# Building the count matrix of the first edge layer from one 128-edge tile per pair of nodes

## The diff under test

The count matrix is now built from pairs of nodes, four pairs to a group. For every pair the setup finds where its edges begin, to the nearest 32 edges, and gathers a window of 128 edges from there out of a table of packed edge words that it has written to DRAM (two series of 25 indirect gathers); edges of other nodes in the window get a low key that matches nothing. The keys of all pairs lie in SBUF as bf16 before the layer begins. In the layer VectorE makes the one-hots of a chunk's eight pairs with two comparisons, 8x128 and 8x98 wide, and TensorE does one product of 98 columns for each pair, into every fourth pair of columns of the group's bank. Tiles of a pair with too many edges for its window, or of edges that are not sorted, go through a loop as before.

```diff
+PAIR = 2
+PPG = GD // PAIR
+PPC = PPG * GPR // NB
+PW = NT * PAIR
+PCOLS = -(-(NP // PAIR) // P)
+PSPAN = PCOLS * P
...
+            key_both = sbuf(l0, "key_both", [P, 2, PSPAN], BF16)
+            rest_lo = sbuf(l0, "rest_lo", [P, COLS])
+            rest_hi = sbuf(l0, "rest_hi", [P, COLS])
+            rest_dst = sbuf(l0, "rest_dst", [P, BLOCKS * P])
+            group_at = sbuf(l0, "group_at", [P, GROUPS])
             iota_lo = sbuf(l0, "iota_lo", [P, P], BF16)
-            iota_hi = sbuf(l0, "iota_hi", [P, GW], F16)
+            iota_hi = sbuf(l0, "iota_hi", [P, PW], BF16)
+            iota_pair = sbuf(l0, "iota_pair", [P, PPG])
...
+                    sp.wait_ge(s_rows_t, -(-BLOCKS // 2))
+                    for k in range(MPT):
+                        at = (k * TABLE * P - k * MARK) * 2
+                        sp.dma_start(flat_table[at:at + BLOCKS * P * P * 2].rearrange("(b p e) -> p b e", p=P, e=2 * P),
+                                     rows_t[:, :, :, :].rearrange("p b e w -> p b (e w)").bitcast(BF16)).then_inc(s_table, 16)
...
+                    for k in range(PCOLS):
+                        pool.indirect_dma_start(
+                            marks[:, k, :].bitcast(F32), None, flat_marks[0:(ROUNDS + 1) * MPR].rearrange("(r d) -> r d", d=MPR),
+                            bass.IndirectOffsetOnAxis(ap=round_of[:, k:k + 1], axis=0)).then_inc(s_marks_in, 16)
+                    pool.wait_ge(s_table, 16 * (MPT + 1))
+                    pool.wait_ge(s_window, 1)
+                    for k in range(PCOLS):
+                        pool.indirect_dma_start(
+                            edges_of[:, k, :, :].rearrange("p e w -> p (e w)").bitcast(BF16), None,
+                            flat_table[0:(MPT * TABLE - 2) * 2 * P].rearrange("(r c) -> r c", c=2 * P),
+                            bass.IndirectOffsetOnAxis(ap=window[:, k:k + 1], axis=0)).then_inc(s_edges[k // BATCH], 16)
...
+                    dve.wait_ge(s_cols, 16)
+                    nc.vector.tensor_scalar(a_bit, dst_cols[:, :], 1, 8, ALU.bitwise_and, ALU.logical_shift_left).then_inc(s_word, 1)
+                    dve.wait_ge(s_word, 1)
...
+                    dve.wait_ge(s_marks_in, 16 * PCOLS)
+                    nc.vector.tensor_tensor(behind, marks, pairs(MPR), ALU.is_lt).then_inc(s_below, 1)
+                    dve.wait_ge(s_below, 2)
+                    nc.vector.tensor_reduce(in_round[:, :], behind, AXX, ALU.add).then_inc(s_below, 1)
+                    dve.wait_ge(s_below, 3)
+                    dve.wait_ge(s_round, 1)
+                    nc.vector.scalar_tensor_tensor(mark[:, :], round_of[:, :], float(MPR), in_round[:, :],
+                                                   ALU.mult, ALU.add).then_inc(s_mark, 1)
...
-                    for k in range(GPR):
-                        nc.vector.tensor_scalar(hit[:, :], tiles_hi[:, :], edge_lo[:, k:k + 1], None,
-                                                ALU.is_ge).then_inc(s_hit, 1)
-                        dve.wait_ge(s_hit, 4 * k + 1)
-                        nc.vector.scalar_tensor_tensor(hit[:, :], tiles_lo[:, :], edge_hi[:, k:k + 1], hit[:, :],
-                                                       ALU.is_le, ALU.mult).then_inc(s_hit, 1)
-                        dve.wait_ge(s_hit, 4 * k + 2)
-                        for to, weight_of in ((glast, up), (gfirst, down)):
-                            nc.vector.tensor_tensor(scratch_t[:, :], hit[:, :], weight_of[:, :], ALU.mult).then_inc(s_hit, 1)
-                            dve.wait_ge(s_hit, 4 * k + (3 if to is glast else 4))
-                            nc.vector.tensor_reduce(to[:, k:k + 1], scratch_t[:, :], AXX, ALU.max).then_inc(s_hits, 1)
-                            dve.wait_ge(s_hits, 2 * k + (1 if to is glast else 2))
...
+                    for i, ks in enumerate(batches):
+                        both_ks = slice(ks[0], ks[-1] + 1)
+                        dve.wait_ge(s_edges[i], 16 * len(ks))
+                        nc.vector.tensor_scalar(low_of[:, both_ks, :], edges_of[:, both_ks, :, 0], 2 * P - 1, None,
+                                                ALU.bitwise_and).then_inc(s_part, 1)
+                        dve.wait_ge(s_part, i + 1)
+                        nc.vector.tensor_tensor(pair_hi[:, both_ks, :], edges_of[:, both_ks, :, 0], low_of[:, both_ks, :],
+                                                ALU.subtract).then_inc(s_pair, 1)
+                        for k in ks:
+                            nc.vector.scalar_tensor_tensor(pair_lo[:, k, :], edges_of[:, k, :, 1], pair_at[:, k:k + 1],
+                                                           low_of[:, k, :], ALU.is_equal, ALU.mult).then_inc(s_pair, 1)
...
-            def make_lows(size, key, lo_hot):
-                return nc.vector.tensor_tensor(lo_hot, iota_lo[:, :].unsqueeze(1).to_broadcast([P, size, P]),
-                                               key[:, :, 0:1].to_broadcast([P, size, P]), ALU.is_equal)
-
-            def make_high(key, hi_hot):
-                return nc.vector.tensor_scalar(hi_hot, iota_hi[:, :], key[:, 1:2], None, ALU.is_equal)
-
-            def group_keys(at, size, g, key):
-                return nc.vector.tensor_tensor(key, keys[:, bass.ds(at, size), :],
-                                               group_at[:, bass.ds(g, 1), :].to_broadcast([P, size, 2]),
-                                               ALU.subtract)
-
-            def take_keys(dve, s, g, k, first, key):
-                dve.wait_ge(s["made"], g + 1)
-                group_keys(first, PAIRS, g, key[:, k % 2, :, :]).then_inc(s["keyed"], 1)
-
-            def group_vector(dve, s, r, t, g, k, first, more_tiles, key, lo_hot, hi_hot):
-                half = k % 2
-                dve.wait_ge(s["keyed"], g + 1)
-                dve.wait_ge(s["taken"], g + 1)
-                make_lows(PAIRS, key[:, half, :, :], lo_hot[:, half * PAIRS:(half + 1) * PAIRS, :])
-                for j in range(PAIRS):
-                    last = make_high(key[:, half, j, :], hi_hot[:, half * PAIRS + j, :])
-                last.then_inc(s["made"], 1)
+            def pair_tiles(st, tag):
+                return {n: sbuf(st, f"{tag}_{n}", shape, dt) for n, shape, dt in (
+                    ("lo_hot", [P, 2, PPC, P], BF16), ("hi_hot", [P, 2, PPC, PW], BF16), ("key", [P, 1 + PPG], F32),
+                    ("rest_lo_hot", [P, PPG, P], BF16), ("rest_hi_hot", [P, PW], BF16))}
+
+            PAIR_SEMS = ("taken", "made", "flushed", "y_keyed", "y_made", "y_taken")
+
+            def make_pairs(dve, s, n, half, at, u):
+
+                dve.wait_ge(s["taken"], n * 2 + 2)
+                nc.vector.tensor_tensor(u["lo_hot"][:, half, :, :], iota_lo[:, :].unsqueeze(1).to_broadcast([P, PPC, P]),
+                                        key_both[:, 0, bass.ds(at, PPC)].unsqueeze(2).to_broadcast([P, PPC, P]), ALU.is_equal)
+                nc.vector.tensor_tensor(u["hi_hot"][:, half, :, :], iota_hi[:, :].unsqueeze(1).to_broadcast([P, PPC, PW]),
+                                        key_both[:, 1, bass.ds(at, PPC)].unsqueeze(2).to_broadcast([P, PPC, PW]),
+                                        ALU.is_equal).then_inc(s["made"], 1)
+
+            def make_rest(dve, s, r, t, o, k, more_tiles, u):
+
                 with dve.If(more_tiles > 0):
-                    dve.reg_mov(t, first + PAIRS)
+                    dve.load([t], record[0:1, bass.ds(o, 1), 0:1, k:k + 1].rearrange("a b c d -> a (b c d)"))
                     with dve.Fori(0, more_tiles):
                         n = dve.snap(r, min_val=0, max_val=1 << 24)
                         tile = dve.snap(t, min_val=0, max_val=COLS - 1)
-                        group_keys(tile, 1, g, key[:, 2, 0:1, :]).then_inc(s["y_keyed"], 1)
-                        dve.wait_ge(s["y_keyed"], n + 1)
-                        make_lows(1, key[:, 2, 0:1, :], lo_hot[:, 2 * PAIRS:2 * PAIRS + 1, :])
-                        make_high(key[:, 2, 0, :], hi_hot[:, 2 * PAIRS, :]).then_inc(s["y_made"], 1)
+                        nc.vector.tensor_scalar(u["key"][:, 0:1], rest_dst[:, bass.ds(tile, 1)], group_at[:, bass.ds(o * GPR + k, 1)],
+                                                None, ALU.subtract).then_inc(s["y_keyed"], 1)
+                        dve.wait_ge(s["y_keyed"], n * 2 + 1)
+                        nc.vector.tensor_scalar(u["key"][:, 1:1 + PPG], iota_pair[:, :], u["key"][:, 0:1],
+                                                rest_lo[:, bass.ds(tile, 1)], ALU.is_equal, ALU.mult).then_inc(s["y_keyed"], 1)
+                        dve.wait_ge(s["y_keyed"], n * 2 + 2)
+                        nc.vector.tensor_tensor(u["rest_lo_hot"][:, :, :], iota_lo[:, :].unsqueeze(1).to_broadcast([P, PPG, P]),
+                                                u["key"][:, 1:1 + PPG].unsqueeze(2).to_broadcast([P, PPG, P]), ALU.is_equal)
```

(118 more changed lines are left out.)

325 lines of the change are left out of this document (211 added, 114 removed).

## What the kernel has to compute

```python
def _L0_gnn_ref(h, weight, gate_weight, norm, src, dst, rel_type):
    h_all = jnp.einsum('nd,rdf->nrf', h, weight)
    gate_all = jnp.einsum('nd,rdo->nro', h, gate_weight)[..., 0]
    msg = h_all[src, rel_type] * norm
    gate = jax.nn.sigmoid(gate_all[src, rel_type])[:, None]
    msg = msg * gate
    out = jax.ops.segment_sum(msg, dst, num_segments=h.shape[0])
    return jax.nn.relu(out)
...
edge_index = jnp.stack([src, dst])
h = jnp.maximum(_layernorm(x, axis=-1), 0.0)
x = x + _L0_gnn_ref(h, L0_gnn_weight, L0_gnn_gate_weight, edge_weight1, src, dst, edge_type_8)
h = jnp.maximum(_layernorm(x, axis=-1), 0.0)
x = x + _L1_gnn_ref(h, edge_index, edge_attr_64, edge_weight, L1_gnn_We1, ...)
h = jnp.maximum(_layernorm(x, axis=-1), 0.0)
x = x + _L2_gnn_ref(h, edge_index, edge_type_9, 6250, L2_gnn_W_msg, ...)
h = jnp.maximum(_layernorm(x, axis=-1), 0.0)
x = x + _L3_gnn_ref(h, edge_index, L3_gnn_W1, L3_gnn_b1, ...)
```

## The kernel as it stood

| what | us |
|---|---|
| median of 3 runs (range) | 6744.64 (6744.06 to 6749.12) |
| the profiled execution, its span | 6737.77, 6735.9 |
| start of the first normalization, behind the setup | 171.0 |
| whole span: PE, DVE, ACT, POOL busy | 5100.5, 3168.5, 1458.5, 3316.3 |
| 1000 to 1600 us (first edge layer): PE, DVE, ACT, POOL busy of 600 | 390.2, 483.5, 107.1, 468.1 |
| the same: granted clock of TensorE, as a share of full speed | 0.73 |
| 3200 to 4200 us (second edge layer): PE, DVE, ACT, POOL busy of 1000 | 829.5, 424.5, 385.1, 757.3 |

### Its profile

How to read it: one execution, slowest core, us unless ns; L and a number is a source line. 1 busy time by engine, 2 the same in 40 slices (tenths; PEclk the granted TensorE clock), 3 DMA queues, 4 the chain that set the end, 5 groups by cost and what they waited for, 6 DMA issues and landing times. The chain is left out here.

```text
span 6735.9 us, 95807 instructions
## 1 busy us (share of the span) xinstructions
PE 5100.5 (76%) x25772; PEld 3055.5 (45%) x25773; DVE 3168.5 (47%) x9879; ACT 1458.5 (22%) x2521; POOL 3316.3 (49%) x3264
## 2 busy tenths in 40 slices
PE   0666666666666664888888888888599869899898
PEld 0334443343444333555555555555344434444444
DVE  6688778887887875444444444443311220000000
ACT  0211111111111112333333333333101121101000
POOL 0077777777777773777777777776000000000000
PEclk9977667777676776888888888888599989999999
DMA  2322222222222222444444444443154245555555
GB/s 62 157 66 86 85 86 86 86 86 86 77 75 86 86 87 85 129 127 137 127 132 133 127 137 128 128 136 103 60 169 156 88 158 192 167 196 194 169 192 158
DMA packets 328522, 812.01 MB, mean 121 GB/s; under 512 B 125187, under 2 KB 139549, under 8 KB 312243
## 3 DMA queue, kind: packets, MB, share of 16 engines
q1 hardware_dynamic: 210924, 514.45, 22.7%
q0 software_dynamic: 103968, 213.28, 11.6%
q10 hardware_dynamic: 13552, 83.24, 3.3%
HBM read 698.26 MB, written 110.80 MB: 120 GB/s over the span
## 5 line engine op out<-in xcount | busy, mean ns | idle before, releaser
L649 POOL DMA_INDIRECT e_rows<-scratch_table,e_staged x1616 | 1756.2, 1087 | 798.9 <-issue 470.2
L1052 POOL DMA_INDIRECT e_rows<-scratch_table,e_staged x1616 | 1537.0, 951 | 585.8 <-issue 455.3
L582 PE MATMUL e_banks<-hi_hot,lo_hot 128*128 128x392 bf16 x3138 | 924.6, 446 | 200.0 <-DVE hi_hot L548 195.7
L161 PE MATMUL e_win<-e_onehot,e_rows 128*128 128x64 f32 x3232 | 611.2, 353 | 596.1 <-DMA e_rows<-scratch_table,e_staged 499.1
L161 PEld LDWEIGHTS e_win<-e_onehot,e_rows 128*128 128x128 f32 x3232 | 577.8, 265 | 773.9 <-issue 770.6
L1346 PE MATMUL c_sums<-ring,parts 128*128 128x512 bf16 (+1 forms) x3822 | 789.4, 368 | 81.2 <-DMA c_bias<-in_conv_b 81.2
L1156 DVE TENSOR_TENSOR e_z<-e_p,e_rows 128x512 f32<-128x512 f32 x404 | 279.5, 692 | 1156.1 <-PE e_p L1100 966.7
L548 DVE TENSOR_SCALAR hi_hot<-iota_hi,key 128x392 bf16<-128x392 f16 x3138 | 794.6, 316 | 0.0
L1570 POOL DMA_DIRECT2D c_w<-in_convT x3 | 1.6, 535 | 1443.6 <-POOLq L66 1443.6
L582 PEld LDWEIGHTS e_banks<-hi_hot,lo_hot 128*128 128x128 bf16 x3138 | 361.7, 130 | 595.6 <-DVE hi_hot L548 344.5
L161 PEld LDWEIGHTS e_win<-e_onehot,e_msg 128*128 128x128 f32 x3232 | 477.2, 212 | 248.5 <-issue 218.0
(11 more groups left out here) (188 smaller groups left out, 4900.2 us busy)
## 6 DMA issues: line engine op xcount, KB each, us to landing
ring<-scratch_counts SPq DMA_DIRECT2D x336, 896.0 KB, 4.7
h<-in_time_rows SPq DMA_DIRECT2D x101, 1024.0 KB
e_rows<-scratch_table,e_staged POOLq DMA_INDIRECT x3232
h<-in_edge_T SPq DMA_DIRECT2D x101, 512.0 KB, 4.1
scratch_counts<-h ACTq DMA_DIRECT2D x12, 3136.0 KB, 10.2
scratch_counts<-type_mem ACTq DMA_DIRECT2D x12, 3136.0 KB, 10.2
scratch_table<-table_tile SPq DMA_DIRECT2D x49, 512.0 KB, 2.6
ring<-scratch_counts SPq DMA_DIRECT2D x28, 224.0 KB, 2.9
```

The source lines that it names most:

```text
L161: last = nc.tensor.matmul(win[:, 0:W], rows[:, j, :], onehot[:, j, :], start=(j == 0), stop=(j == J - 1))
L582: return nc.tensor.matmul(bank, lo_hot[:, slot, :], hi_hot[:, slot, :], start=start, stop=stop)
L649: pool.indirect_dma_start(rows[:, b, j, :], None, A["table0"], bass.IndirectOffsetOnAxis(ap=staged[:, half, b * J + j:b * J + j + 1], axis=0),
L1052: pool.indirect_dma_start(rows[:, b, j, :], None, A["table1"], bass.IndirectOffsetOnAxis(ap=staged[:, half, b * J + j:b * J + j + 1], axis=0),
```

## A guess before measuring

The prediction took GpSimd's gathers to bound the first edge layer. A gain of 216 us there plus 25 us in the setup made 241 us, giving 6504 us, range 6450 to 6580.

## Timing with the edit

Slower: a run takes 4.0% more time than it did.

The changed kernel takes 7012.78 us (median of 8 runs, 7003.22 to 7025.14), against 6747.48 us for the kernel before in the same series: a ratio of 1.0395, with a 95% interval of 1.0383 to 1.0406. The profiled executions have spans of 7011.8 and 6735.9 us.

| us from the start | before | after | difference |
|---|---|---|---|
| first normalization begins (the setup is over) | 171.1 | 137.9 | -33.2 |
| first gather of the first edge layer | 323.7 | 290.8 | -32.9 |
| its last gather | 2571.1 | 2848.5 | +277.4 |
| first gather of the second edge layer | 2665.7 | 2942.5 | +276.8 |
| end of the span | 6735.9 | 7011.8 | +275.9 |

A forecast was written before the change was run, and what follows sets the result against it.

The forecast's parts named there:

- GpSimd's gathers bound the layer, and other engines' work counts only by what it does to them.: First edge layer: GpSimd issues 720 gathers in 1000 us, 782.2 us of work, with only 9.4 us waiting for VectorE.
- The four 392-element comparisons with one operand hold the gathers of the kernel before.: First edge layer, L548: a gather whose end falls into these comparisons takes 1.18 us and ends just behind them.
- A comparison with two tensor operands leaves the gathers alone, so they fall to 0.95 us and the layer gains 216 us.: First edge layer: with comparisons of L544's form, gathers fall to 0.95 us; 0.134 us for each of 1616 gathers, 216 us.
- VectorE's comparisons shrink from 3.4 to some 2.4 us a chunk, so VectorE doesn't become the bound.: First edge layer: comparisons fall from 3.4 to 2.4 us a chunk; VectorE and TensorE both stay below 5.0 us.
- The setup gains 25 us.: Setup: the tile search on VectorE goes, 50 indirect gathers of some 63 us come; 25 us off the 171 us.
- The way to the other side.: First edge layer: two long comparisons hold gathers, 6.1 us for each of 392 chunks, 6930 us; chance of slower 0.05.

## Review

### Why the prediction was wrong

The main cause: VectorE's two wide comparisons with two tensor operands, 1.22 and 0.97 us back to back, hold up nearly every gather that GpSimd begins inside them until both are over (137 of 147 from 600 to 1600 us). With GpSimd as the bound this lengthened the mean gather from 1086 to 1288 ns, a chunk from 5.56 to 6.35 us, and the first edge layer by 310 us; the setup gave back 33 us, and the kernel became 3.95% slower. With the two comparisons left out the gathers took 944 ns and the kernel 6480.91 us, 532 us less; with the same comparisons only pulled apart by four short one-hots it took 6820.04 us, 193 us less.

- *GpSimd's gathers bound the layer, and other engines' work counts only by what it does to them.* Right: GpSimd is busy or in its gap of 0.30 us for 997 of 1000 us after the change too. TensorE's granted clock fell from 0.73 to 0.50 and cost nothing: without the comparisons, at the same 0.50, a chunk took 4.99 us.
- *The four 392-element comparisons with one operand hold the gathers of the kernel before.* This held. With the 512-element two-operand comparison replaced by four short ones and the 392-element ones kept, the gathers got no shorter, 1125 instead of 1086 ns, and the kernel took 6792.44 us.
- *A comparison with two tensor operands leaves the gathers alone, so they fall to 0.95 us and the layer gains 216 us.* This step failed. It rested on one gather of 0.94 us beside a two-operand comparison that began 0.40 us after the gather had. Such a comparison doesn't disturb a gather that is under way (in the changed kernel 100 gathers begun 0.1 to 1 us ahead of the pair took 0.94 to 0.99 us); it stops one that begins inside it. In the changed kernel such a gather ends 0.82 us behind the end of the pair of comparisons, however far into the first it began, short of its last 0.14 us. The kernel before had this case too: of 292 gathers begun inside a two-operand comparison from 600 to 1600 us, 283 took more than 0.96 us. Most of these ended 0.12 us behind the 392-element row that follows at once, so in them the two can't be told apart; but seven ended 0.82 us behind the two-operand comparison, with the row still running, as the gather of 1136.86 does (the kernel before, start us, us; L544 is the two-operand comparison, L548 the row):

```profile
1136.56 0.67 DVE L544 TENSOR_TENSOR lo_hot<-iota_lo,key 128x512 bf16<-128x512 bf16 x1
...
1136.86 1.20 POOL L649 DMA_INDIRECT e_rows<-scratch_table,e_staged  x1 [0.30 <-issue]
1137.16 1.20 DVE L548 TENSOR_SCALAR hi_hot<-iota_hi,key 128x392 bf16<-128x392 f16 x4
```

The Trainium skill ("SBUF — State Buffer", section "Who interferes with whom") states that a VectorE instruction with two inputs in SBUF contends with a GpSimd instruction that reads SBUF, since its second input comes over the shared read interface. The trace agrees: a gather reads its row numbers from SBUF, and the longest held one from 600 to 1600 us took 2.99 us instead of 0.94. The layer's gain of 216 us was also counted over 48 gathers too many, those of the last three rounds, which have no such comparisons (6 us).

- *VectorE's comparisons shrink from 3.4 to some 2.4 us a chunk, so VectorE doesn't become the bound.* Right, but beside the point: they became shorter in sum, 2.18 us, and hurt more, because they became one unbroken stretch. Gathers that aren't held start every 1.25 us. If they start at any time alike, a stretch of length L above that stops one gather for L - 0.62 us on average, and a shorter one costs L x L / 2.5 on average. By this estimate, 2.18 us in one piece cost 1.56 us a chunk (measured: 1.38), 1.22 and 0.97 us apart cost 0.97 (measured: 0.87), and each halved, four parts of 0.56 to 0.69 us with short one-hots between, cost 0.63 (measured: 0.49, with a time of 6675.5 us).
- *The setup gains 25 us.* Right in kind; it was 33 us: the search of 84 us went, and the two series of 25 gathers ended at 125 us.
- *The way to the other side.* The prediction named it, two wide comparisons that hold the gathers, at 6.1 us a chunk and 6930 us, and gave slower a chance of 0.05. It came, with 6.35 us a chunk: the hold is 1.38 us, not 1.1. To give it so little weight on a single row was the error.

The loss was thus not one of the pairs, the setup or the products. With the one-hots made by 16 short comparisons with one operand the changed kernel took 6620.2 us, 0.9815 times before (0.9798 to 0.9831), with gathers of 947 ns.

What stays open: why the 392-element one-operand comparisons hold gathers, and not all of them, and rows of eight 128- and 98-element ones don't. No run varied the length of a one-operand comparison alone, and the 392-element ones also read fp16 where the short ones read bf16. The time that one instruction takes isn't enough to explain it: four 64-element fp32 one-hots take 0.98 to 1.06 us in a row, four 392-element comparisons mostly 1.00 to 1.01; yet in the run with both wide comparisons left out, where the one-hots still ran beside the gathers, no gather from 600 to 1600 us took more than 0.97 us.

### What to carry to other kernels

Where GpSimd issues the gathers that bound a stage, ask of every VectorE instruction beside them how long a gather that begins inside it must wait, and not only how long VectorE is busy; merging two instructions into one long stretch can cost more than the merged work saves. Look in the trace for gathers that begin inside the instruction as well as for those already under way, and plot the end of the gather against the end of the instruction: an end at a constant distance shows a hold. If a two-operand comparison must stay, cut it up with instructions that don't hold, or take short ones with one operand.

### What the hardware showed that was not expected

- A gather of 0.94 us stopped by a two-operand VectorE instruction ends 0.81 to 0.82 us behind that instruction's end, in the setup (behind 1.83 us of fp32 and int32) and in the layer (bf16), so it is stopped at about 0.12 us after its begin. Two such instructions back to back count nearly as one stretch: of 147 gathers begun inside the two wide comparisons from 600 to 1600 us only ten got in between the two, and these had begun in the last 0.14 us of the first. A reduction of 2.29 us with one tensor operand, longer than either, let a gather in (seen once, in the setup).
- The four fp32 one-hots of 64 elements with two scalars (0.98 to 1.06 us in a row) let a gather in.
- A product with 98 columns took 282 ns from begin to end at a granted clock of 0.50, one with 392 columns 440 ns at about 0.72. As products overlap, TensorE's busy time is the better measure: 139.5 us for 1261 products after, 416.7 us for 1436 before, so 111 and 290 ns each, for a quarter of the columns at the lower clock.
